# Router scores of the first mixture layer computed after the gate and up products of the shared expert's first group

## What was changed

The scores are computed behind the gate and up products of the first group instead of ahead of them. VectorE makes the choice after the first group's six multiplications, while TensorE runs that group's down products. TensorE counts the choices after three chunks of the second group, and VectorE's four stages (adding up, placing experts, placing tokens, weighing) follow the multiplications 9 to 12 instead of 1 to 4. The two PSUM banks of the down products are swapped, so that the first down product does not write the bank of the scores; the second one waits until the scores are read. The wait for the placed tokens ahead of the first group's downs becomes a wait for the read of the counts ahead of the second group's downs. ScalarE computes the exponentials of the choice after the silus of the first group. One semaphore of the constants is merged with another to free one. The second mixture keeps its order.

```diff
@@ -936,13 +936,15 @@
                 E = EXPERTS[l]
                 pe.wait_ge(s_gate_split, 2)
 
-                for t in range(NT):
-                    for c in range(2):
-                        rows = slice(HALF * c, 128)
-                        mm = product(ps[:G, 6, t * E:(t + 1) * E],
-                                     [x[rows, c, t * G:(t + 1) * G] for x in (xh, xl)],
-                                     (gh[l][rows, c, :], gl[l][rows, c, :]), c == 0, c == 1)
-                mm.then_inc(m["lgp"], 1)
+                def logits():
+
+                    for t in range(NT):
+                        for c in range(2):
+                            rows = slice(HALF * c, 128)
+                            mm = product(ps[:G, 6, t * E:(t + 1) * E],
+                                         [x[rows, c, t * G:(t + 1) * G] for x in (xh, xl)],
+                                         (gh[l][rows, c, :], gl[l][rows, c, :]), c == 0, c == 1)
+                    mm.then_inc(m["lgp"], 1)
 
                 def count_choices():
 
@@ -952,7 +954,7 @@
                     nc.tensor.matmul(ps[:, 7, 0:NT * E], ones[:G, :], oh[:, 2, :, 0:E],
                                      start=True, stop=True).then_inc(m["cnt"], 1)
 
-                def shared_expert(e, extra=None):
+                def shared_expert(e):
                     n, ny = 3 * HC * e, NT * e
                     pe.wait_ge(s_wd, 16 * (e + 1))
                     for gi, tiles in enumerate(GROUPS):
@@ -969,24 +971,30 @@
                             for i in range(3):
                                 product_halves(outs[i], left[i], right, True).then_inc(m["gup"], 1)
                             n += 3
-                            if extra and n == 3:
-                                extra()
+                            if n == 3 * HC // 2:
+                                pe.wait_ge(m["dne"], len(GROUPS[0]))
+                                count_choices()
                         pe.wait_ge(m["mul"], n)
-                        if extra and gi == 0:
-                            pe.wait_ge(m["idx"], 1)
+                        if n == HC:
+                            logits()
+                        if n == 2 * HC:
+                            pe.wait_ge(m["based"], 1)
                         for j, t in enumerate(tiles):
+                            if ny == 1:
+                                pe.wait_ge(m["ex"], 1)
                             if ny % NT >= 2:
                                 pe.wait_ge(m["dne"], ny - 1)
                             for q in range(HC):
-                                mm = nc.tensor.matmul(ps[:G, 6 + ny % 2, 0:D], hsh[:, q, j * G:(j + 1) * G],
+                                mm = nc.tensor.matmul(ps[:G, 7 - ny % 2, 0:D], hsh[:, q, j * G:(j + 1) * G],
                                                       wd[:, 0, q, :], start=q == 0, stop=q == HC - 1)
                             mm.then_inc(m["dnp"], 1)
                             ny += 1
                     pe.wait_ge(m["dne"], ny)
                 if l == 0:
                     pe.wait_ge(s_shared_split, PIECES)
-                    shared_expert(0, count_choices)
+                    shared_expert(0)
                 else:
+                    logits()
                     count_choices()
                     pe.wait_ge(m["hot"], 1)
                     for n, (k, t) in enumerate(itertools.product(range(2), range(NT))):
@@ -1318,9 +1326,11 @@
             def experts(l):
                 m, b = M[l], B[l]
                 E = EXPERTS[l]
-                act.wait_ge(m["ex"], 1)
-                nc.scalar.activation(tmp[:, 0, :, 0:E], tmp[:, 0, :, 0:E], ACT.Exp).then_inc(m["exr"], 1)
-                nc.scalar.activation(pw[:, 1, :], pw[:, 1, :], ACT.Exp).then_inc(m["exr"], 1)
+                def exponentials_of_choice():
+
+                    act.wait_ge(m["ex"], 1)
+                    nc.scalar.activation(tmp[:, 0, :, 0:E], tmp[:, 0, :, 0:E], ACT.Exp).then_inc(m["exr"], 1)
+                    nc.scalar.activation(pw[:, 1, :], pw[:, 1, :], ACT.Exp).then_inc(m["exr"], 1)
 
                 def split_att1(k):
                     if k == 0:
@@ -1339,11 +1349,15 @@
                             nc.scalar.activation(silu[:, n % 2, 0:w], ps[:, 2 * (n % 3), 0:w], ACT.Silu, scale=XW
                                                  ).then_inc(m["silu"], 1)
                             n += 1
+                        if n == HC:
+                            exponentials_of_choice()
                         if e == 0 and gi < 2:
                             for k in range(4 * gi, min(4 * gi + 4, ATT1_PARTS)):
                                 split_att1(k)
                 if l == 0:
                     shared_expert(0)
+                else:
+                    exponentials_of_choice()
                 act.wait_ge(m["idx"], 1)
                 pairs = blocks_of(act, l)
 
@@ -1500,7 +1514,7 @@
             nc.vector.tensor_copy(imageb[:, :], cst[:, C_IMAGE:C_IMAGE + G])
             nc.vector.tensor_copy(otherb[:, :, :], cst[:, C_OTHER:C_OTHER + G].unsqueeze(1).to_broadcast([128, 3, G])
                                   ).then_inc(s_setup, 1)
-            dve.wait_ge(s_const_ps, 1)
+            dve.wait_ge(s_crep, 1)
             dve.wait_ge(s_tokb, 16)
             nc.vector.tensor_tensor(crow[:, :], ps[:1, 5, 0:D], tokb_sb[:, :], ALU.add).then_inc(s_crow, 1)
 
@@ -1582,7 +1596,7 @@
 
             for t in range(3):
                 sum_squares(t)
-            dve.wait_ge(s_crep, 2)
+            dve.wait_ge(s_crep, 3)
             nc.vector.tensor_scalar(cs_sb[:, 0, :], ps[:G, 4, 0:D], -1.0, None, ALU.mult)
             link(nc.vector.tensor_copy(cs_sb[:, 1, :], ps[:G, 6, 0:D]))
             centre(0)
@@ -1864,8 +1878,13 @@
                 if l == 1:
                     op.then_inc(m["idx"], 1)
 
-                link(nc.vector.tensor_tensor(base[:, :, 0:E], ps[:G, 6, 0:NT * E].rearrange("p (t e) -> p t e", e=E),
-                                             cum[:G, 0:NT, 0:E], ALU.add))
+                own = nc.vector.tensor_tensor(base[:, :, 0:E], ps[:G, 6, 0:NT * E].rearrange("p (t e) -> p t e", e=E),
+                                              cum[:G, 0:NT, 0:E], ALU.add)
+                if l == 0:
+                    own.then_inc(m["based"], 1)
+                    dve.wait_ge(m["based"], 1)
+                else:
+                    link(own)
                 link(nc.vector.scalar_tensor_tensor(out=base[:, :, 0:E],
                                                     in0=obeg[:G, 0:E].unsqueeze(1).to_broadcast([G, NT, E]),
                                                     scalar=float(BLOCK[l]), in1=base[:, :, 0:E],
@@ -1937,6 +1956,7 @@
             def experts(l):
                 m, b = M[l], B[l]
                 stages = [add_up, place_experts, place_tokens, weigh]
+                stages_from = 3 * HC // 2
 
                 def split_att1(k):
                     dve.wait_ge(s_att1_hi, k + 1)
@@ -1955,12 +1975,14 @@
                                                            scalar=XW, in1=silu[:, n % 2, 0:w], op0=ALU.mult,
                                                            op1=ALU.mult).then_inc(m["mul"], 1)
                             n += 1
-                            if 1 <= n <= len(stages):
-                                stages[n - 1](l)
+                            if 0 <= n - stages_from < len(stages):
+                                stages[n - stages_from](l)
+                        if n == HC:
+                            choose(l)
                         for j, t in enumerate(tiles):
                             dve.wait_ge(m["dnp"], ny + 1)
 
-                            nc.vector.scalar_tensor_tensor(out=h[:, t, :], in0=ps[:G, 6 + ny % 2, 0:D], scalar=0.5,
+                            nc.vector.scalar_tensor_tensor(out=h[:, t, :], in0=ps[:G, 7 - ny % 2, 0:D], scalar=0.5,
                                                            in1=h[:, t, :], op0=ALU.mult, op1=ALU.add
                                                            ).then_inc(m["dne"], 1)
                             if e == 0 and gi == len(GROUPS) - 1:
@@ -1987,11 +2009,11 @@
                                 op.then_inc(m["comb"], 1)
                         dve.wait_ge(m["comb"], t + 1)
                         nc.vector.bn_stats(st6[:, t, :], h[:, t, :]).then_inc(n_stat, 1)
-                choose(l)
                 if l == 0:
                     shared_expert(0)
                     dve.wait_ge(m["dne"], NT)
                 else:
+                    choose(1)
                     for stage in (add_up, place_experts, place_tokens):
                         stage(1)
                     tokens_of_slots()
```

(6 more changed lines are left out.)

## The program it belongs to

```python
x = hidden_states.reshape(-1, H)                      # 1152 tokens, H = 192, I = 768, E = 16, K = 2
g = jnp.einsum('nh,shi->sni', x, shared_wg)
u = jnp.einsum('nh,shi->sni', x, shared_wu)
shared_out = jnp.einsum('sni,sih->snh', jax.nn.silu(g) * u, shared_wd).mean(axis=0)
router_logits = x @ gate_w.T
routing_weights = jax.nn.softmax(router_logits, axis=-1)
topk_w, topk_idx = jax.lax.top_k(routing_weights, K)
topk_w = topk_w / (topk_w.sum(axis=-1, keepdims=True) + 1e-08)
combine = jnp.zeros((N, E), x.dtype).at[jnp.arange(N)[:, None], topk_idx].add(topk_w)
ge = jnp.einsum('nh,ehi->eni', x, wg)
ue = jnp.einsum('nh,ehi->eni', x, wu)
ye = jnp.einsum('eni,eih->enh', jax.nn.silu(ge) * ue, wd)
routed_out = jnp.einsum('ne,enh->nh', combine, ye)
return (shared_out + routed_out).reshape(B, T, H)
```

## Baseline

| what | value |
|---|---|
| median of 3 runs | 811.82 us (806.68 to 812.39) |
| the profiled execution's own time | 806.38 us |
| its span, first to last instruction | 804.5 us |
| busy: TensorE, VectorE, ScalarE, GpSimd | 83%, 60%, 42%, 19% of the span |
| mean granted TensorE clock | 0.90 |
| granted clock 180 to 186, 186 to 192, 192 to 198 us | 0.50, 0.66, 1.00 |
| granted clock 198 to 204, 204 to 210, 210 to 216 us | 0.70, 0.73, 1.00 |
| scores on TensorE (line 696) | 178.19 to 186.41 us |
| gate and up products, first group | 186.41 to 207.5 us, TensorE idle 2.30 and 3.13 us inside for the multiplications |
| choice on VectorE (lines 1804 to 1824) | 186.52 to 191.2 us |
| gate and up products, second group | 217.07 to 227.5 us, first down product at 229.09 |
| three multiplications, second group | 221.78 to 223.66 us |
| the first group's six multiplications (line 1954) | start at 192.93, 196.94, 201.34, 206.35, 208.01 and right behind |

### Its profile

One profiled execution on the slowest core, in us unless ns is written; L12 is line 12 of the kernel. 1 busy time (PEld: TensorE's weight loads), 2 busy tenths in 40 slices (PEclk: granted clock), 3 DMA queues, 4 the chain that ended last, 5 costly groups with the idle time before them and its releaser, 6 DMA issues. The chain is left out here.

```text
span 804.5 us, 20255 instructions
## 1 busy us (share of the span) xinstructions
PE 668.0 (83%) x8001; PEld 562.6 (70%) x8001; DVE 482.0 (60%) x1102; ACT 336.2 (42%) x666; POOL 151.8 (19%) x159
## 2 busy tenths in 40 slices
PE   3995799857898899999988848999998615999992
PEld 1694799854566799999956636888887514676772
DVE  2687488765533554555414474877875574877760
ACT  1253466431122544454411123544553212776761
POOL 3223000000560000000055000000000006186854
PEclk9997999857898999999999958999998555999997
DMA  7756400030323787888531000000000135576623
GB/s 167 225 166 242 148 3 4 3 88 1 96 68 114 182 229 228 225 239 230 166 89 54 1 0 2 11 6 11 11 10 5 50 85 129 141 181 161 168 32 69
DMA packets 38367, 81.26 MB, mean 101 GB/s; under 512 B 7767, under 2 KB 19279, under 8 KB 38278
## 3 DMA queue, kind: packets, MB, share of 16 engines
q1 hardware_dynamic: 29046, 65.19, 29.1%
q0 software_dynamic: 9248, 15.03, 7.3%
HBM read 65.75 MB, written 15.32 MB: 101 GB/s over the span
## 5 line engine op out<-in xcount | busy, mean ns | idle before, releaser
L1622 DVE SCALAR_TENSOR_TENSOR shared<-wraw,shared 128x768 f16<-128x768 f32 x75 | 71.4, 954 | 13.5 <-ACT shared L1203 12.4
L1203 ACT ACTIVATE shared<-wraw 128x768 f16<-128x768 f32 x75 | 62.6, 838 | 17.8 <-DMA wraw<-e_wa 17.4
L1039 PE MATMUL ps<-wd,hb 128*96 128x192 f32 x384 | 66.2, 329 | 0.7 <-ACT ysb L1374 0.7
L1039 PEld LDWEIGHTS ps<-wd,hb 128*96 128x96 f32 x384 | 61.1, 163 | 3.4 <-issue 3.4
L592 POOL DMA_INDIRECT big<-slots,slot_i x22 | 21.8, 992 | 177.6 <-SPq L534 171.1
L1339 ACT ACTIVATE silu<-ps 128x432 f32<-128x432 f32 (+1 forms) x36 | 17.9, 501 | 85.8 <-PE ps L413 81.3
L981 PE MATMUL ps<-wd,big 128*108 128x192 f32 x264 | 44.4, 328 | 8.6 <-DVE big L1954 8.6
L630 POOL DMA_INDIRECT slots<-work,tok_out x24 | 44.2, 1840 | 35.5 <-issue 22.8
L606 POOL COPY tok_in<-tok_of 108x3 uint32<-108x3 uint32 (+1 forms) x9 | 7.4, 821 | 227.6 <-DVE tok_of L1922 227.6
L981 PEld LDWEIGHTS ps<-wd,big 128*108 128x108 f32 x264 | 42.5, 173 | 11.1 <-DVE big L1954 11.1
L583 POOL DMA_INDIRECT slots<-xn,slot_i x22 | 23.8, 1081 | 139.1 <-DVE slot_i L1881 132.7
(11 more groups left out here) (304 smaller groups left out, 2213.0 us busy)
## 6 DMA issues: line engine op xcount, KB each, us to landing
wraw<-e_wa SPq DMA_DIRECT2D x48, 288.0 KB, 3.6
wd<-e_wd SPq DMA_DIRECT2D x24, 576.0 KB, 5.7
wraw<-e_wa SPq DMA_DIRECT2D x48, 192.0 KB, 3.7
slots<-zero POOLq DMA_DIRECT2D x11, 576.0 KB, 9.2
wraw<-e_wa SPq DMA_DIRECT2D x48, 96.0 KB, 4.5
big<-w SPq DMA_DIRECT2D x4, 907.5 KB
shared<-xcol SPq DMA_DIRECT2D x7, 408.4 KB
xg<-slots SPq DMA_DIRECT2D x16, 144.0 KB, 5.4
```

The lines of the kernel that those rows point to most:

```text
L1039: mm = nc.tensor.matmul(ps[:BT[l], 7, j * D:(j + 1) * D], hb[:, s, o:o + BT[l]], wd[:, s, q, :], start=q == 0, stop=q == HC - 1)
L1203: nc.scalar.mul(wah[s][:, p, :], wraw[:, p, :], W_SCALE).then_inc(B[l]["wh"], 1)
L1622: nc.vector.scalar_tensor_tensor(out=wal[s][:, p, :], in0=wraw[:, p, :], scalar=W_SCALE, in1=wah[s][:, p, :], op0=ALU.mult, op1=ALU.subtra ...
```

## Expected

TensorE and a side chain (VectorE's slot numbers, GpSimd's 22 scatters) set the first block's start; the later chain would now delay it: 811.8 + 10.9 + 2 = 825 us, 8 times in 10 between 816 and 832.

## Measured

New time over old: 1.0123, so slower.

The changed kernel took 822.7 us (median of four runs, 816.61 to 830.08) against 812.07 us before (806.68 to 812.39). The ratio is 1.0123, 95% interval 1.0077 to 1.0169, which is 10.0 us of 812.07, with an interval of 6.3 to 13.7 us. The run of 830.08 us counts as slow and is left out of the ratio; the median of the other three is 819.87 us. The profiled execution took 819.87 us, its span is 818.0 us: 13.5 us more than the span of before. That is more than the timed 10.0 us, for the execution profiled before (806.38 us) was as quick as the quickest of its kernel.

A forecast was written before the change was run, and what follows sets the result against it.

The forecast's parts named there:

- Before the change the side chain had 11 us of slack: Ahead of the first expert block: after slot numbers and 22 scatters, rows are there at about 242.8, TensorE at 253.90.
- The slot numbers at 228.4: VectorE's slot numbers, after the choice and the moved count, come at 228.4, 22 us later than before.
- TensorE through at 254 to 256: End of the shared expert: TensorE gets through at about 254 to 256, then waits for the rows.
- First block 10.9 us later: Start of the first expert block: the rows land at 264.8, against a start at 253.9 before, so 10.9 us later.
- 2 us more for a new half-clock stretch in the first block: In the first expert block: the idle stretch before it leaves TensorE at half clock, an estimated 2 us more.
- The strongest counter-case: First group: long gate and up products raise the clock earlier, up to 6 us off; about 815 us; within 1% 0.12.

## Review

### Why the prediction was right

The forecast was 825 us, slower by over 1%; measured were 822.7 us and a ratio of 1.0123 (1.0077 to 1.0169). The main cause was named rightly: **the slot numbers come 24 us later, the 22 scatters behind them take 30 us, and so the rows of the first expert block arrive 9.5 us after TensorE is ready for them.** With nothing changed but the scatters of the old kernel held back to about the new kernel's time, that kernel took 820.66 instead of 810.11 us, ratio 1.0121: as much as the measured 1.0123. The forecast came to 13 us more, measured were 10.0 us (6.3 to 13.7). That it came so close is in part luck, for the terms below were off in opposite directions.

- *Before the change the side chain had 11 us of slack.* Right, and it was a little more. I had added 2.5 us for the landing of the last scatter and 3.6 us for the load of the rows; the trace of the kernel before has 2.3 us to the issue of the load and 2.3 us for it, since the 3.6 us were a median that took in the loads of later blocks. So the rows were there at 241.3 and the slack was 12.6 us. The last scatter moved by 24.45 us within the stage (from 65.39 to 89.84 us after its start), and what exceeds the slack, 11.8 us, is what the first block moved (82.60 to 94.43).
- *The slot numbers at 228.4.* They came at 230.64. Two terms were far off, in opposite directions. I took 12 us at half clock for the first group's products as before; the clock came up after 5.3 us (178.80 to about 184.1), and the six multiplications were over at 193.4 instead of 195.6. And I took 4.1 us at full clock for the scores; they took 7.7 us (193.45 to 201.1), since the clock fell to 0.50 in the midst of them. The choice took 4.7 us as forecast, but the downs beside it 9.75 us instead of 9.05, the first of them at half clock. From the copy of the totals to the slot numbers it was 13.4 us instead of 13. (Products are TensorE's; the downs are the down products of a group.)
- *TensorE through at 254 to 256, as the placing stalls it in the second group about as long as it did in the first.* The last addition to h was done at 257.2. The stall was longer: 9.65 us idle ahead of the downs, with nothing on TensorE between 222 and 231, where the first group before had 7.1 us in three pieces (2.30, 3.13 and 1.68). The downs then took 9.98 us instead of 8.05, the first of them at half clock. In the two profiled executions this end is 3.6 us later within the stage. With 6 scatters instead of 22 in either kernel, so that TensorE does not wait for the rows, the changed order still took 815.3 us against 811.99 us for the old one, 0.4 to 0.5% longer, give or take 0.3%. The traces of that pair show only 0.9 us of it within the stage, so where the rest arises is not shown. This part is hidden behind the wait for the rows, so it does not add to the slowdown; it is what would be left if the rows came in time.
- *First block 10.9 us later.* 12.4 us in the profiled executions, 0.6 of them from before the stage. The slot numbers were later than forecast and the slack larger, so the two errors nearly cancel.
- *2 us more for a new half-clock stretch in the first block.* This term was wrong, though small: the kernel before ran its first block mostly at half clock too (granted 0.62 from 254 to 258 and 0.53 from 258 to 262; the changed one 0.50 and 0.64 over the same two stretches from 266), so the longer wait had next to nothing to take away. From the first block to the end the changed kernel needs 551.7 us against 550.6. Four variants of the two kernels, run to test this account, need 551.4 to 552.6 us, the two without a long wait for the rows no less than the two with one, so the 1.1 us are no sign of a cost of the wait. Without this term the forecast would have been 822.7 us.
- *The strongest counter-case* was an early rise of the clock, worth up to 6 us, which would leave 815 us. The early rise happened, but brought the multiplications forward by only 2.2 us, and the scores, 3.6 us longer than forecast at half clock, lost it again.

Which part of the change does it: with the scores and the choice put back to their old place, and only count and placing beside the second group, the kernel took 817.82 us (ratio 1.0088) and the slot numbers still came 22 us later within the stage (57.06 instead of 34.96). The scores' move adds 1.7 us to that in the traces; the intervals of the two ratios (1.0059 to 1.0118 and 1.0077 to 1.0169) overlap, so its own share of the time is not settled.

The change could not bring what its form suggests. Before, the placing stalled TensorE in the first group (idle 2.30 and 3.13 us between chunks, and a stretch at half clock). Beside the second group the same VectorE chain, from 217.22 to 230.8, had TensorE's products beside it only until 221.7. So the stall did not go away: it moved, became one stretch of 9.65 us, and the chain behind it, the serial scatters, started 24 us later.

ScalarE now loads an activation table (the function that it computes with) three times in this stage instead of twice: once ahead of the first silus, and at 192.77 and 205.82 for the exponentials and back, 1.28 us each. The Trainium skill, page "ScalarE: Activation LUTs", section "What ACT_TABLE_LOAD costs", gives 1283 ns for one load, which the trace agrees with. The last two lie in idle stretches of ScalarE (it waits 9.01 us for VectorE after the one, 7.76 us for TensorE before the silu that needs the other) and cost nothing.

### What to carry to other kernels

Before work is moved to a later place, follow what depends on its result down to the engine that needs it, and subtract the slack from the shift: here 24.5 us of lateness less 12.6 us of slack gave 11.8 us in the traces and 10.0 us timed. Here the long serial chain on a side engine (22 scatters, 30 us) was worth an early start, though its producer held up the main engine for some microseconds. A shift smaller than the slack was not tried. To test such a claim cheaply, add one wait that delays the side chain in the old kernel and leave all else alone. And read the price of a transfer from the very transfer that matters: the median of its kind had 3.6 us where this one took 2.3.

### What the runs showed of the hardware that was not expected

- A busy TensorE can lose its clock. In the changed kernel it ran the scores, products of 16 columns, back to back from 193.45, after 1.44 us idle. The granted clock was 1.00 from 193 to 194, 0.69 from 194 to 195 and 0.50 from 196 to 201. The distance from one triple of products to the next grew from 0.24 us to 0.37 us, and the scores took 7.7 us, nearly the 8.2 us that they took at half clock before. The idle alone does not explain it. With the scores put back to their old place the same 1.44 us idle stood ahead of the downs, and the clock stayed at 1.00 through them (202 to 210 us). With the changed order and 6 scatters instead of 22 the clock fell only 3.4 us into the scores (they start at 194.87; 1.00 from 197 to 198, 0.64 from 198 to 199, 0.50 after). What brings the fall was not isolated.
- Full clock came back sooner with the gate and up products first than with the scores first. With the scores first TensorE stayed at half clock for 11.9 us in the kernel before (178.19 to about 190.1), and for 12.1, 13.5 and 12.5 us in the three variants of that order. With the gate and up products first it was 5.3 us (178.80 to about 184.1) in the changed kernel and 3.5 us in its variant with 6 scatters instead of 22 (181.14 to about 184.6).
- Two executions of the same sequence can differ. Up to the slot numbers the changed kernel does the same work with 22 scatters or with 6, but in the second, where the clock fell later, the slot numbers came 2 us earlier within the stage (56.70 against 58.74).
